# Dense layer formed transposed, bias and residual rows added by products, and TensorE filler products

**Trace summary.** One profiled execution on the slowest core, in us unless ns is written; L12 is line 12 of the kernel. 1 busy time (PEld: TensorE's weight loads), 2 busy tenths in 40 slices (PEclk: granted clock), 3 DMA queues, 4 the chain that ended last, 5 costly groups with the idle time before them and its releaser, 6 DMA issues.

```text
span 212.8 us, 6675 instructions; the slowest of 8 cores (208.0 to 212.8 us)
## 1 busy us (share of the span) xinstructions
PE 188.9 (89%) x2919; PEld 162.6 (76%) x2919; DVE 167.2 (79%) x292; ACT 147.1 (69%) x290; POOL 22.2 (10%) x30
## 2 busy tenths in 40 slices
PE   0189979999999975999999999698899999999992
PEld 0188959888888865999989888673357988888850
DVE  1477898885999999998999998658855899990152
ACT  3356373899999999999799799981561897720002
POOL 3000522300000000000000000297410000000000
PEclk9999999999999996799999999999889999999999
DMA  3999965934000003222200003565559565000002
GB/s 66 243 404 310 354 214 46 339 78 188 0 3 0 0 3 99 87 68 80 79 3 3 3 3 123 174 101 152 142 82 401 154 233 229 2 3 0 3 0 99
DMA packets 7261, 24.32 MB, mean 114 GB/s; under 512 B 1072, under 2 KB 1088, under 8 KB 5696
## 3 DMA queue, kind: packets, MB, share of 16 engines
q1 hardware_dynamic: 7232, 23.89, 36.6%
HBM read 23.35 MB, written 0.54 MB: 112 GB/s over the span
## 4 chain that ended last, share of the span: by engine, by line
PE 74%; DVE 9%; DMA 5%; issue 4%; ACT 2%; POOL 2%; SPq 1%; DVEq 0%; POOLq 0%
PE ps L532 16%; PE ps L382 16%; PE ps L384 15%; PE ps L383 15%; PE ps L536 8%; DMA region_b<-in_xT 5%; PE ps L514 2%; DVE region_x L880 2%; POOL ln_r L357 1%; ACT region_x L687 1%; PE ps L480 1%; PE ps L599 1%; SPq L282 1%; DVE region_g L890 1%; POOL ln_r L371 1%
## 5 line engine op out<-in xcount | busy, mean ns | idle before, releaser
L711 ACT ACTIVATE region_g<-region_b,big_s 128x256 fp8e4<-128x256 f32 x202 | 82.8, 501 | 4.1 <-DMA region_b<-s1T_dram 4.1
L532 PEld LDWEIGHTS ps<-region_w,region_g 128*128 128x128 fp8e4 x768 | 38.9, 102 | 8.0 <-issue 8.0
L532 PE MATMUL ps<-region_w,region_g 128*128 128x66 f16 x768 | 40.1, 199 | 5.4 <-issue 5.4
L536 PE MATMUL ps<-region_w,mask_u 128*128 128x66 f16 x384 | 38.8, 198 | 0.0
L382 PE MATMUL ps<-region_b,region_g 128*128 128x256 f16 (+1 forms) x144 | 36.0, 261 | 0.3 <-DVE region_b L1206 0.2
L384 PE MATMUL ps<-region_b,region_g 128*128 128x256 f16 (+1 forms) x144 | 36.1, 261 | 0.0
L383 PE MATMUL ps<-region_b,region_g 128*128 128x256 f16 (+1 forms) x144 | 36.1, 261 | 0.0
L384 PE MATMUL ps<-region_a,region_x 128*128 128x256 f16 x128 | 34.9, 273 | 0.0
L383 PE MATMUL ps<-region_a,region_x 128*128 128x256 f16 x128 | 34.9, 273 | 0.0
L382 PE MATMUL ps<-region_a,region_x 128*128 128x256 f16 x128 | 34.9, 273 | 0.0
L536 PEld LDWEIGHTS ps<-region_w,mask_u 128*128 128x128 fp8e4 x384 | 25.6, 100 | 0.0
(11 more groups left out here) (174 smaller groups left out, 411.7 us busy)
## 6 DMA issues: line engine op xcount, KB each, us to landing
region_s<-in_w SPq DMA_DIRECT2D x16, 256.0 KB, 3.4
region_s<-in_w SPq DMA_DIRECT2D x4, 1024.0 KB, 6.3
region_b<-in_xT SPq DMA_DIRECT2D x3, 1024.0 KB, 13.9
region_g<-in_adjT SPq DMA_DIRECT2D x2, 1024.0 KB, 23.3
region_g<-in_w_seqT SPq DMA_DIRECT2D x4, 256.0 KB, 6.7
region_b<-in_xT SPq DMA_DIRECT2D x2, 512.0 KB, 8.8
region_g<-in_w_seq SPq DMA_DIRECT2D x1, 1024.0 KB, 19.2
region_b<-s1T_dram SPq DMA_DIRECT2D x1, 1024.0 KB, 11.9
```

The costliest lines, as they stand in the source:

```text
L532: pe.matmul(acc[:, hh * 2 * V1:(hh + 1) * 2 * V1], g_f8[:, 2 * q + hh, j, own], w[:, j, hh, part * 2 * V1:(part + 1) * 2 * V1], start=(fir ...
L536: last = pe.matmul(acc.rearrange("p (h k c) -> p h k c", k=2, c=V1)[:, :, 1, :], mask_f8[:, j, own], w[:, j, :, (2 * part + 1) * V1:(2 * p ...
L711: inst = act.activation(g_f8[:, 2 * q + hh, j, :], s1_rows[:, 2 * q + hh, :], ACT.Sigmoid, bias=big_s2[:, j, 2 * q + hh:2 * q + hh + 1], s ...
```

**Starting point.**

- time, median of 2 runs: 214.3 us (213.41 to 215.18)
- the profiled execution: its time: 214.49 us
- the profiled execution: its span (slowest core, core 4): 212.8 us
- spans of cores 0 to 7: 209.8, 212.1, 211.8, 209.5, 212.8, 208.0, 211.1, 208.6 us
- mean granted TensorE clock of cores 0 to 7: 0.984, 0.988, 0.992, 0.981, 0.976, 1.000, 0.988, 0.990
- busy on core 4: PE, DVE, ACT, POOL: 189, 167, 147, 22 us
- chain that ended last, by engine: PE 74%, DVE 9%, DMA 5%, issue 4%, ACT 2%, POOL 2%

**Reference program.**

```python
x = x + gnn(layernorm(x), adj, ...)          # graph attention, 16 heads, then @ W_out + b_out, elu
# the expert layer, run on n = layernorm(x), result added to x:
x_attn = (layernorm(n) * ln_g + ln_b) @ attn_w + attn_b + n     # "the dense layer"
h = gelu(x_attn @ w1[e] + b1[e])             # each core is one expert: 256 rows, 512 -> 2048
y = h @ w2[e] + b2[e]                        # 2048 -> 512
out = gelu(y @ next_w + next_b)
```

**Modification.** Transposed dense layer, moved bias rows, filler products, new order.

The dense layer is written with its 512 outputs on partitions, so that its result is `xaT` already. Its bias enters by two one-row products for each 128x128 block, and the residual rows `xn` by a product with a scaled identity. The bias row product (`dense_bias`) moves to the beginning of the last two pairs of attention. Twenty-four products that nothing reads (`keep_clock`, 13 + 3 + 6 + 2) are put in TensorE's list. The subtraction of 1 from `x1` moves from ScalarE before the elu to the last addition. VectorE's list is reordered.

```diff
+TURN_AT = 3
-        ps_md = [ps[:, u, :] for u in range(A)]
+        ps_md = [ps[:, 1 - u, :].rearrange("p (k c) -> p k c", k=K) for u in range(A)]
@@ TensorE
-                    last = pe.transpose(ps[:, 6 + n % 2, u * P:(u + 1) * P], hid[k % 2][:, u, :], ident[:, :])
+                    last = pe.transpose(ps[:, 6, (n % 2 * A + u) * P:(n % 2 * A + u + 1) * P], hid[k % 2][:, u, :], ident[:, :])
...
-                    pe.wait_ge(num_done, PAIRS - 2)
-                last = pe.matmul(ps_md[1], b_col[:, k:k + 1].to_broadcast([P, P]), wattn_f[:, k, :],
+                last = pe.matmul(ps[:, 7, :], b_col[:, k:k + 1].to_broadcast([P, P]), wattn_f[:, k, :],
...
+            def keep_clock(n):
+                for _ in range(n):
+                    pe.matmul(ps[:, 3, 0:OWN], ones_u8[:, :].bitcast(F8), mask_f8[:, 0, :], start=True, stop=True)
...
+                if q >= PAIRS - 2:
+                    for k in range(2):
+                        dense_bias(2 * (q - PAIRS + 2) + k)
...
             out_projection(K - 2, [1])
-            dense_bias(0)
+            keep_clock(13)
             turn_hidden(K - 1, [1], K)
-            dense_bias(1)
+            keep_clock(3)
             out_projection(K - 1, [1], K)
-            dense_bias(2)
-            dense_bias(3)
+            keep_clock(6)
...
-            def dense(u, between):
+            def dense_bias_in(u):
+                pe.wait_ge(battn_lo_done, 1)
+                pe.wait_ge(scaled_made, 3)
+                pe.wait_ge(num_done, PAIRS + 1)
+                for d in range(K):
+                    part = slice(d * P, (d + 1) * P)
+                    pe.matmul(ps_md[u][:, d, :], battn_hi[:, part], ones_wide[:, :], start=(d == 0), stop=False, ...)
+                    pe.matmul(ps_md[u][:, d, :], battn_lo[:, part], ones_wide[:, :], start=False, stop=False, ...)
+            def dense(u, turn_next):
                 pe.wait_ge(xl_lo_done, u + 1)
                 pe.wait_ge(wattn_lo_done, K)
-                if u == 0:
-                    pe.wait_ge(num_done, PAIRS + 1)
-                else:
-                    pe.wait_ge(b_added, 1)
                 own = slice(u * P, (u + 1) * P)
-                for k in range(K):
-                    if k == K // 2:
-                        transpose_rows(*between)
-                    last = three(ps_md[u], xl_hi[:, k, own], xl_lo[:, k, own], wattn_hi[:, k], wattn_lo[:, k],
-                                 k == 0, k == K - 1)
-                last.then_inc(md_done, 1)
+                for d in range(K):
+                    part = slice(d * P, (d + 1) * P)
+                    if turn_next and d == TURN_AT:
+                        transpose_rows(z, 1, xh_ready, xh_turned)
+                    for k in range(K):
+                        last = three(ps_md[u][:, d, :], wattn_hi[:, k, part], wattn_lo[:, k, part], xl_hi[:, k, own],
+                              xl_lo[:, k, own], False, u == 0 and k == K - 1, skip_group_check=True)
+                if u == 0:
+                    last.then_inc(md_done, 1)
+            def rows_in(u):
+                pe.wait_ge(xn_done, u + 1)
+                for d in range(K):
+                    last = pe.matmul(ps_md[u][:, d, :], xn[:, u, d * P:(d + 1) * P], ident_scaled[:, :],
+                                     start=False, stop=(u == 1), skip_group_check=True)
+                if u == 1:
+                    last.then_inc(md_done, 1)
+            next_bias_in(0)                  # bias_rows_in(u, 1) once x1_done is u + 1
+            for u in range(A):
+                dense_bias_in(u)
             transpose_rows(z, 0, xh_ready, xh_turned)
-            pe.wait_ge(x1_done, A)
-            for u in range(A):
-                bias_rows_in(u, 1)
-            dense(0, (z, 1, xh_ready, xh_turned))
-            dense(1, (z, 0, xa_ready, xa_turned))
+            next_bias_in(1)
+            rows_in(0)
+            keep_clock(2)
+            dense(0, True)
+            dense(1, False)
+            rows_in(1)
...
                     last = hidden_layer(fp, slice(u * P, (u + 1) * P))
-                    if (u, fp) == (0, 0):
-                        transpose_rows(z, 1, xa_ready, xa_turned)
@@ ScalarE
-            act.wait_ge(x_res_in, 16)
-            act.activation(x1[:, :, :], x1[:, :, :], ACT.Copy, bias=-1.0).then_inc(x_less_one, 1)
+            act.wait_ge(b_added, 1)
+            act.activation(battn_hi[:, :], row_vecs[0:1, 1, :], ACT.Copy, scale=BS).then_inc(battn_hi_done, 1)
...
             def xa_high(u):
-                act.wait_ge(xa_turned, u + 1)
-                act.activation(xaT_hi[:, :, u * P:(u + 1) * P], ps_tr[u], ACT.Copy, scale=XS).then_inc(xa_hi_done, 1)
+                act.wait_ge(md_done, u + 1)
+                act.activation(xaT_hi[:, :, own], ps_md[u], ACT.Copy, scale=1.0 / WS).then_inc(xa_hi_done, 1)
...
             act.activation(warm[:, :], blocks[:, :], ACT.Gelu).then_inc(table_loaded, 1)
+            expert_hi(1)
             xl_high(1)
             norm_once(1)
-            expert_hi(1)
@@ VectorE (bias_rows, add_bias, dense_out: the first kept, the others deleted; battn_low new)
+            bias_rows()
             last_out(0)
-            expert_lo(0, 0)
-            dve.wait_ge(x_less_one, 1)
+            battn_low()
+            dve.wait_ge(x_res_in, 16)
             elu_low(0)
             elu_high(0)
             last_out(1)
             row_statistics(0)
             row_variance(0)
-            expert_lo(0, 1)
+            expert_lo(0, 0)
             norm_twice(0)
             elu_low(1)
             elu_high(1)
             row_statistics(1)
+            row_variance(1)
             xl_low(0)
-            row_variance(1)
-            bias_rows()
             norm_twice(1)
-            add_bias(0)
+            expert_lo(0, 1)
             xl_low(1)
-            dense_out(0)
-            add_bias(1)
             xa_low(0)
-            dense_out(1)
             xa_low(1)
...
-                dve.tensor_tensor(y_rows[:, u, :], y_rows[:, u, :], x1[:, u, :], ALU.add).then_inc(out_ready, 1)
+                dve.scalar_tensor_tensor(y_rows[:, u, :], y_rows[:, u, :], -1.0, x1[:, u, :], ALU.add, ALU.add)\
+                    .then_inc(out_ready, 1)
```

More of the change, by code:

```diff
@@ L141, in gat_moe_kernel @@
         ident = sb("ident", [P, P], F32)
+        ident_scaled = sb("ident_scaled", [P, P], F32)
+        battn_hi, battn_lo = (sb(f"battn_part{i}", [1, D], F16) for i in range(2))
+        ones_wide = sb("ones_wide", [1, P], F16)
         ones_mean = sb("ones_mean", [P, P], F32)
@@ L208, in gat_moe_kernel @@
         wseqT_in = [sem(f"wseqT_in{m}") for m in range(K)]
+        scaled_made = sem("scaled_made")
         consts_made, blocks_made, a_made = sem("consts_made"), sem("blocks_made"), sem("a_made")
@@ L229, in gat_moe_kernel @@
         prod_done, w_hi_done, w_ready = sem("prod_done"), sem("w_hi_done"), sem("w_ready")
-        x_less_one, table_loaded = sem("x_less_one"), sem("table_loaded")
+        table_loaded = sem("table_loaded")
         bias_hi_done, bias_lo_done = sem("bias_hi_done"), sem("bias_lo_done")
@@ L249, in gat_moe_kernel @@
         xl_hi_done, xl_lo_done = sem("xl_hi_done"), sem("xl_lo_done")
-        md_done, xnb_done, xa_ready = sem("md_done"), sem("xnb_done"), sem("xa_ready")
-        xa_turned, xa_hi_done, xa_lo_done = sem("xa_turned"), sem("xa_hi_done"), sem("xa_lo_done")
+        battn_hi_done, battn_lo_done, md_done = sem("battn_hi_done"), sem("battn_lo_done"), sem("md_done")
+        xa_hi_done, xa_lo_done = sem("xa_hi_done"), sem("xa_lo_done")
         h_done, h_gelu, hhi_done, hlo_done = sem("h_done"), sem("h_gelu"), sem("hhi_done"), sem("hlo_done")
@@ L340, in _ @@
             pool.memset(ones_small[:, 1, :], WS * HS / BS).then_inc(consts_made, 1)
+            pool.memset(ident_scaled[:, :], 0.0).then_inc(scaled_made, 1)
+            pool.memset(ones_wide[:, :], WS * XS / BS).then_inc(scaled_made, 1)
             pool.wait_ge(consts_made, 6)
@@ L343, in _ @@
                                pattern=[[-1, P]], channel_multiplier=1).then_inc(consts_made, 1)
+            pool.wait_ge(scaled_made, 2)
+            pool.affine_select(out=ident_scaled[:, :], in_=ident_scaled[:, :], compare_op=ALU.not_equal, fill=WS * XS,
+                               base=0, pattern=[[-1, P]], channel_multiplier=1).then_inc(scaled_made, 1)
             pool.wait_ge(blocks_made, 1)
@@ L600, in transpose_rows @@
                 last.then_inc(done, 1)
-            def dense(u, between):
+            def dense_bias_in(u):
[4 more added lines that the diff above has]
+                    part = slice(d * P, (d + 1) * P)
+                    pe.matmul(ps_md[u][:, d, :], battn_hi[:, part], ones_wide[:, :], start=(d == 0), stop=False,
+                              skip_group_check=True)
+                    pe.matmul(ps_md[u][:, d, :], battn_lo[:, part], ones_wide[:, :], start=False, stop=False,
+                              skip_group_check=True)
@@ L604, in dense @@
```

(46 more changed lines are left out.)

**Effect.** The kernel now needs 0.63% more time.

The changed kernel takes 216.31 us (median of 33 runs, 214.46 to 222.43), the kernel before, run beside it, 215.34 us (32 runs). The ratio is 1.0063, 95% interval 1.0036 to 1.0091: about 1.3 us slower, where 1.2 us faster was forecast. Ratios here leave out executions in which one die ran slower, medians do not, which is why the two can differ a little.

The account below looks back on a forecast made before the run. No engine was taken as full between attention and the first expert layer; from the dense layer on TensorE carries the chain. Gains of about 1.6 us (core 4) and 0.9 (core 1) gave 1.2 off: 213.1 us, range 211.0 to 214.5.

Parts of the forecast that it names:

- The bias products fall into waits at the end of attention and cost nothing: End of attention: the bias products fall into TensorE's waits for the masks and cost nothing; no length given.
- The row products replace the transposes of the first tile: TensorE before the first expert product: identity products of the rows replace the first tile's transposes; no saving counted.
- 0.46 us of transposes: TensorE between the first expert products: the second tile's transposes vanish on both cores, 0.46 us saved.
- 0.2 us of wait: TensorE: the wait for the split of the first tile goes, some 0.2 us saved.
- The clock is worth 0.7 us: First dense half, core 4: granted clock 0.50 against core 1's 1.00; counted as little more than 0.7 us.
- The order of VectorE brings 0.3 us: VectorE: first weight part no longer before elu_low(0), perhaps 1 us; other moves cost, leaving 0.3 us of gain.
- The sum: 0.7 + 0.46 + 0.2 + 0.3: about 1.6 us on core 4, 0.9 on core 1; 1.2 us off.
- The strongest way to the other side: Fillers, bias row and later turning each push the chain 0.5 us, second dense half waits: 215.0 us; no separate chance.
- the fillers: Products that nothing reads, 13 of them ahead of turning the last hidden tile: could push the chain by 0.5 us.
- the bias row: VectorE's bias_rows, 0.69 us, now ahead of last_out(0): could push the chain by 0.5 us.
- the later turning: Second tile turned after three quarters of the first dense half: could push the chain by 0.5 us.

**Why the prediction was wrong.**

The forecast was 213.1 us and faster by 1.2; measured was a ratio of 1.0063 (1.0036 to 1.0091), slower by about 1.3 us. The main cause: the change puts more float32 work on TensorE's path ahead of the expert than it takes off, and TensorE then carries the path in the very stretch where its clock falls. Counted from VectorE's last mask of attention, a mark that all cores have, the first expert product comes 1.3 to 1.4 us later than before on cores at full clock and about 2 us later on cores where the clock falls; 0.7 us of it is won back behind that product. In the compared executions (30 of the kernel before, beside the experiments, and 28 of the changed one) cores whose mean clock was at least 0.997 took 209.3 us before and 209.5 after, the others 210.5 and 212.1; the first kind is a quarter of the cores in both. The slowest core of an execution took 212.7 and 214.3 on average.

**"The bias products fall into waits at the end of attention and cost nothing."** This step failed. The forecast gave them no length. One float32 product with 512 columns has two records in the trace, of about 0.45 us each, so that the four take 3.5 us (two groups of 1.8 and 1.7 in the chain). The two longer waits of TensorE there come to 1.96 us in the kernel before. Its chain, core 4 (start, us; "issue" is idle time, and the second piece ends 0.1 us behind VectorE's mask):
```profile
132.52 0.82 issue
...
135.02 1.14 issue
```
Attention's last products come 0.8 us later, on all eight cores of the profile. With one bias product instead of four, the one core at full clock that ended attention as early as before reached the expert 0.66 us sooner. In the tail the same products had lain where TensorE waited for VectorE and ScalarE, and kept it at work: with the bias products moved in the kernel before, and its PSUM banks changed as that requires, TensorE was busy 1.46 us of four where it had been busy 3.54, the clock fell on eight cores instead of four, and the kernel took 1.0159 (1.0084 to 1.0234) times as long. The changed kernel has the same move and a ratio of 1.0063, so the rest of it seems to win some of that back; which part does was not shown.

**"The row products replace the transposes of the first tile."** This step failed too: they were counted as no dearer than those transposes, four for 0.45 us, and nothing was put down for the second tile, whose 0.46 us of transposes was counted as gone. They are real float32 products, two records each: 0.95 us for a tile at full clock, 1.86 on the core where the clock had fallen, and both tiles have them. The Trainium skill, FP8 and Floating Point Precision, TensorE Precision Notes, says that true FP32 takes four passes through the array; this trace agrees, with a 128x128 block at 0.24 us (0.95 / 4) against 0.055 for a float16 product. Without the row products the first expert product came 1.5 us sooner at full clock (25.07 against 26.57 us behind the mask), and the kernel took 1.0002 (0.9957 to 1.0047) times the time before, the only run made from the changed kernel whose time came back to that of the kernel before. The 0.46 us of transposes and the 0.2 us of wait that the forecast counted as saved were saved (from the first expert product to the end 51.2 us instead of 51.9 on seven of eight cores), and paid back more than once.

**"The clock is worth 0.7 us."** The size was near for the kernel before: a fall there delayed the first expert product by 0.9 to 1.1 us. The step from it failed, that fillers would win it. With them the clock fell on five of eight cores in the profile, against four before, and a fall now costs 1.6 us at that product. Before, the second tile was turned within the first dense half, and at full clock TensorE waited 0.4 us for it there and 0.1 at the second half, so that a slower clock was in part hidden; now row products, fillers and first half stand in one row, and tile 1 is turned only after three quarters of that half. Turned after one quarter, a fall cost 1.2 to 1.4 us. The fillers do act: without them all eight cores fell, and the mean granted clock over the compared runs was 0.9804 instead of 0.9897. But the kernel without fillers took 1.0074 (1.0037 to 1.0111), no different from 1.0063. The Trainium skill, TensorE: Matmul & The Clock Gate, What's actually happening, says that the throttled state is the default and activity lifts it. These traces agree with the direction: with the bias products moved in the kernel before, less work of TensorE (1.46 us of four against 3.54) went with earlier and longer falls. They also show a fall behind a stretch in which TensorE was busy 3.96 of 4 us, with 0.8 us idle just before it.

**"The order of VectorE brings 0.3 us."** The mechanism was right, but its gain was used up by the bias products. VectorE's sums for the last tile of attention (last_out(1)) start 10.35 us behind the mask in the kernel before, 10.43 in the changed kernel, and 9.81 on six of eight cores with one bias product instead of four. The elu of the first tile no longer waits for a weight part, but with four products it waits for ScalarE's exponential (L841), whose input TensorE delivers 0.8 us later. Core 4 before, then core 4 after, then core 7 with one bias product; the mask stands at 134.84, 134.29 and 129.38 (start, us, what):
```profile
145.19 0.22 DVE L1079 TENSOR_TENSOR acc_s<-ps,c_own 128x66 f32<-128x66 f32 x1
...
143.18 0.90 DVE L1206 SCALAR_TENSOR_TENSOR x<-region_w,x 128x512 f32<-128x512 f32 x1 [2.04 <-ACT region_w L841]
144.72 0.22 DVE L1123 TENSOR_TENSOR acc_s<-ps,c_own 128x66 f32<-128x66 f32 x1
...
139.19 0.21 DVE L1122 TENSOR_TENSOR acc_s<-ps,c_own 128x66 f32<-128x66 f32 x1
```
With the bias products moved in the kernel before, in VectorE's old order, the same sums start at 10.4 to 10.5 us.

**The sum.** The terms add up to 1.66 us on core 4 and 0.96 on core 1. Taken off their spans of 212.8 and 212.1 us they bring both to 211.1 us, which is 1.7 us off; the 1.2 us of the forecast lies between the two sums and follows from neither.

**"The strongest way to the other side."** It named the fillers, the bias row and the later turning at 0.5 us each. The late turning is confirmed: turning early brought the first expert product 0.7 us forward at full clock. The fillers put off the turning of the last hidden tile by 0.4 us (11.9 against 11.5). The bias row was not tried alone. With the early turning the time did not fall (1.0082, 1.0050 to 1.0113), although the cores at full clock took 208.7 us against 209.2 in the kernel before beside it: the slowest core took 214.0 against 212.3. In its profile TensorE lost 2.5 and 2.8 us on two cores to weights of the expert that had not landed.

What stays open: why the clock falls on some cores and not on others with the same instructions, why the expert's weights land late on some cores, and how much of each single cost reaches the time. With one bias product instead of four the time was 1.0082 (1.0044 to 1.0120), although one core was 0.66 us sooner at the expert; the intervals are as wide as the effects.

**What to carry to other kernels.**

Work that stood in a wait of TensorE was free here and kept the clock up as well; before moving such work, measure its length in the trace and add up the waits at the new place. Count records as well as durations, for a float32 product is not a transpose of the same shape. When a stage is made to run wholly on one engine, ask what a slower clock of that engine cost before and what it costs now, and judge by the core that it hits.

**What the runs showed of the hardware that was not expected.**

- Two cores of one execution with the same program differ in whether the clock falls: in the kernel before four of eight had it fall between attention and the expert, in the changed kernel five, without the row products seven, without fillers eight.
- A transpose of a float32 128x128 block took 0.11 us of TensorE (four in 0.45), a float32 product of that size 0.24, at the same clock of 1.00.
- The expert's weights landed too late on some cores only: TensorE waited 2.5 and 2.8 us for them on two of eight with tile 1 turned early, 3.3 us on one of eight without fillers, 0.6 us on one of eight in the changed kernel, and not at all in the kernel before.
